# Hybrid two-layer model: gate sums laid out by block, rotary preparation moved forward, and four gated heads in flight on tiles of up to four blocks

## The diff under test

The gate sums are laid out with the block outermost, in DRAM and on chip, and come in four pieces (block 0, block 1, blocks 2 and 3, blocks 4 to 7); the distance row of tile 1 is made before the attention starts, and stored and loaded before the two large pieces. Tiles with up to four blocks (T % 8 below 4) go through functions of their own without hardware loops, with four heads in flight: each head has a quarter of E, A and AT and one bank of scores, and its clamp is written into the diagonal block of E. Of the rotary preparation, two groups of transposes, four projections and four rotations stand in the end of the first feed-forward network, and two rotations behind the last residual's statistics. VectorE splits only head groups 0 and 1 (of four) of batch 0, one after the other; GpSimd splits groups 2 and 3 while the plan runs. GpSimd's fills of the stacks and its addition of the output bias move, the tiles of batch 1 are rotated two at a time from step 2 to 5, and the butterfly factors come later.

```diff
-POOL_FACTORS = {2: 1, 4: 1, 6: 1, 7: 1, 8: 1, 9: 1, 10: 1, 11: 1, 12: 1, 13: 2, 14: 3, 15: 3}
+POOL_FACTORS = {6: 1, 7: 2, 8: 2, 9: 2, 10: 2, 11: 2, 12: 2, 13: 2, 14: 1, 15: 1}
...
-        GB = BIG[:, 16384:24576].rearrange("p (h s) -> p h s", h=H)
+        GB = BIG[:, 16384:24576].rearrange("p (j h s) -> p j h s", j=NI, h=H)
...
-        sums = nc.dram_tensor("sums", (H, NT, P), F32, kind="Internal").ap()
-        GB_CHUNKS = [(0, 1), (1, NI)]
+        sums = nc.dram_tensor("sums", (NT, H, P), F32, kind="Internal").ap()
+        GB_CHUNKS = [(0, 1), (1, 2), (2, 4), (4, NI)]
...
+        SMALL = 4
+        quarter = lambda t, h: t[:, (h % 4) // 2, BANK * (h % 2):BANK * (h % 2) + BANK]
+        small_wt = lambda h: WT[:, (h % 4) // 2, P * (h % 2):P * (h % 2) + P]
...
+        def qk_bank(T):
+            return T % 4 if T < NI else (6, 7, 0, 1)[T % 4]
...
+                rows = sums[NI * b + lo:NI * b + hi, :, :].rearrange("(o t) h p -> o (t h p)", o=1)
+                sp.dma_start(GB[:, lo:hi].rearrange("p j h s -> p (j h s)"),
+                             rows.broadcast_to([P, (hi - lo) * H * P])).then_inc(gb_ready[chunk], 16)
...
             store_distances(0)
             sp.wait_ge(gr_ready, 1)
-            sp.dma_start(sums.rearrange("h t p -> (h t) p"), GR).then_inc(gr_stored, 16)
+            sp.dma_start(sums.rearrange("t h p -> (t h) p"), GR).then_inc(gr_stored, 16)
             sp.wait_ge(gr_stored, 16)
             sums_everywhere(0, 0)
             load_distances(0)
-            for chunk in range(1, len(GB_CHUNKS)):
+            store_distances(1)
+            sums_everywhere(0, 1)
+            load_distances(1)
+            for chunk in range(2, len(GB_CHUNKS)):
                 sums_everywhere(0, chunk)
-            for T in range(1, NT):
+            for T in range(2, NT):
                 store_distances(T)
                 load_distances(T)
                 if T == NI:
...
+            def small_scores(T, h):
+
+                n = P * (T % NI + 1)
+                mm(bank(h % 4, n), XNT[:, P * T:P * T + P], KZ[:, h, 0:n], start=True, stop=True).then_inc(scores_ready, 1)
+
+            def small_transposes(T, h):
+                bk, use = tr_use(T, h // 2, h % 2, 0)
+                pe.wait_ge(weighted, T * H + h + 3)
+                pe.wait_ge(tr_ev[bk], use + 1)
+                for j in range(T % NI + 1):
+                    last = nc.tensor.transpose(bank(4 + bk)[:, P * j:P * j + P], quarter(A, h)[:, P * j:P * j + P], ident)
+                last.then_inc(tr_psum[bk], 1)
+
+            def small_values(T, h):
+                bk, use = tr_use(T, h // 2, h % 2, 0)
+                pe.wait_ge(tr_ev[bk], use + 2)
+                for j in range(T % NI + 1):
+                    last = mm(bank(6 + T % 2, D), quarter(AT, h)[:, P * j:P * j + P], V[:, j, h * D:h * D + D],
+                              start=False, stop=False, skip_group_check=True)
+                last.then_inc(values_done, 1)
+
+            def attend_small(b):
+
+                late = []
+                for h in range(4):
+                    small_scores(b * NI, h)
+                for T in range(b * NI, b * NI + SMALL):
+                    if T >= 2:
+                        pe.wait_ge(x_ready[1], T - 1)
+                    mm(bank(6 + T % 2, D), XNT[:, P * T:P * T + P], ident, start=True, stop=False, skip_group_check=True)
+                    for h in range(H):
+                        small_transposes(T, h)
+                        if h < 4:
+                            small_scores(T, h + 4)
+                        elif T % NI < SMALL - 1:
+                            small_scores(T + 1, h - 4)
+                        elif h in (5, 7):
+                            scores(T + 1, 0, (h - 5) // 2)
+                        late.append((T, h))
+                        if len(late) > 2:
+                            small_values(*late.pop(0))
+                for T, h in late:
+                    small_values(T, h)
+
             for b in range(NB):
                 prep_wait(pe, (b + 1) * NPREP)
-                for i in range(NI):
+                attend_small(b)
+                for i in range(SMALL, NI):
                     attend(b * NI + i)
+
+            def project(T):
+                pe.wait_ge(xt_ready[2], T // GROUP + 1)
+                if T == 0:
+                    pe.wait_ge(b_load, 32 + 80)
+                if T in (2, 3):
+                    pe.wait_ge(xt_ready[2], T - 1)
+                elif 4 <= T < NI:
+                    pe.wait_ge(qk_ready, T - 3)
+                elif T == NI:
+                    pe.wait_ge(x_ready[2], NT)
+                elif NI + 2 <= T < NI + 4:
+                    pe.wait_ge(qk_ready, T - NI + 3)
+                elif T >= NI + 4:
+                    pe.wait_ge(qk_raw, T - NI - 3)
+                mm(bank(qk_bank(T), 2 * D), XNT[:, P * T:P * T + P], BWQ, start=True, stop=True).then_inc(qk_psum, 1)
...
+                    if f == 0 and p == NT // 2 + 1:
+                        for T in (2, 3):
+                            project(T)
                     if p >= 2:
                         down(p - 2)
+                    if f == 0 and p == NT // 2:
+
+                        pe.wait_ge(h_ready, NT // 2)
+                        for g in range(2):
+                            ln_transposes(2, g, 2 + g, XN)
+                        for T in (0, 1):
+                            project(T)
 
             ffn(0)
...
+                for T in (4, 5):
+                    project(T)
+                ln_transposes(2, 2, 4, XN)
+                for T in range(6, NI + 4):
+                    project(T)
+                ln_transposes(2, 3, 5, XN)
+                for T in range(NI + 4, NT):
+                    project(T)
...
@@ -962,9 +1041,12 @@
                     if kind in ("kT", "q1T", "q2T"):
                         if kind == "kT":
 
-                            pe.wait_ge(parts_ready[0], 2)
-                            if b == 1:
-                                pe.wait_ge(parts_ready[1], 1)
+                            if u == 0:
+                                pe.wait_ge(parts_first, 2)
+                            elif u == 1:
+                                pe.wait_ge(parts_second, 1)
+                            else:
+                                pe.wait_ge(parts_pool, min(u - 1, 3))
                         if kind == "q2T":
 
                             pe.wait_ge(maxrow_ready, NC * u + e[2] + 1)
...
+            def small_decay(T, h):
+                n, i = T * H + h, T % NI
+                if n >= 4:
+                    act.wait_ge(weighted, n - 1)
+                act.wait_ge(clamp_ready, n + 1)
+                e = quarter(E, h)
+                if i > 0:
+                    nc.scalar.activation(e[:, 0:P * i].rearrange("p (j s) -> p j s", j=i), GB[:, 0:i, h, :], ACT.Exp,
+                                         bias=GT[:, h + T * H:h + T * H + 1], scale=-1.0)
+                diag = e[:, P * i:P * i + P]
+                nc.scalar.activation(diag, diag, ACT.Exp, scale=-1.0).then_inc(decay_ready, 1)
+
+            def small_evac(T, h):
+                n, bk = T * H + h, h % 2
+                if n >= 4:
+                    act.wait_ge(values_done, n - 1)
+                act.wait_ge(tr_psum[bk], h // 2 + halves_before(T) + 1)
+                w = P * (T % NI + 1)
+                nc.scalar.copy(quarter(AT, h)[:, 0:w], bank(4 + bk, w)).then_inc(tr_ev[bk], 1)
 
...
+                for h in range(4):
+                    small_decay(b * NI, h)
+                for T in range(b * NI, b * NI + SMALL):
+                    for h in range(H):
+                        if h < 4:
+                            small_decay(T, h + 4)
+                        elif T % NI < SMALL - 1:
+                            small_decay(T + 1, h - 4)
+                        elif h >= 6:
+                            decay(T + 1, 0, h - 6)
+                        small_evac(T, h)
+                for i in range(SMALL, NI):
...
+                    if f == 0 and p == NT // 2:
+                        for g in range(2):
+                            evac_xt(2, g, 2 + g)
...
+                def raw(T):
                     act.wait_ge(qk_psum, T + 1)
-                    nc.scalar.copy(QK[:, T, :], bank(QK_BANK[T % 4], 2 * D)).then_inc(qk_raw, 1)
+                    nc.scalar.copy(QK[:, T, :], bank(qk_bank(T), 2 * D)).then_inc(qk_raw, 1)
+
+                evac_xt(2, 2, 4)
+                for T in range(NI, NI + 4):
+                    raw(T)
+                evac_xt(2, 3, 5)
+                for part in range(3):
+                    act.wait_ge(part_done, part + 1)
+                    for n in range(len(QPART)):
+                        if QPART[n] == part:
+                            last = nc.scalar.copy(stack_dest(QST, 0, n), stack_piece(part, 0, 0))
+                    if part < 2:
+                        for T in range(NI + 4 + 2 * part, NI + 6 + 2 * part):
```

(199 more changed lines are left out.)

77 lines of the change are left out of this document (10 added, 67 removed).

## The program it belongs to

```python
def _L0_attn_a_ref(x, ...):                      # gated attention, 8 heads of 128
    q, k, v = x @ Wq.T, x @ Wk.T, x @ Wv.T       # each (b, t, H, 128)
    g = -jax.nn.softplus(x @ Wg.T + bg)
    lam = jax.nn.softplus((x @ Wdl.T).reshape(b, t, H, 12) + Lparam[None, None])
    G = jnp.cumsum(g, axis=1)
    scores = jnp.einsum('bthd,bshd->bhts', q, k) * scale
    decay = jnp.exp(jnp.where(mask, Gh[:, :, :, None] - Gh[:, :, None, :], -jnp.inf))
    lamw = jnp.einsum('bthl,tsl->bhts', lam, lvl_oh)   # lvl: log2 class of the distance t - s
    y = jnp.einsum('bhts,bshd->bthd', scores * decay * lamw, v).reshape(b, t, H * HD)
    return layer_norm(y @ Wo.T + x)

def _L0_attn_b_ref(x, Wq, Wkv, Wout, bout):      # rotary attention, 16 heads of 8
    q, kv = rotary(split(x @ Wq)), rotary(split(x @ Wkv))
    attn = jax.nn.softmax(jnp.einsum('bmd,bnd->bmn', q * SCALE, kv), axis=-1)
    return merge(jnp.einsum('bij,bjd->bid', attn, kv)) @ Wout + bout

x = x + _L0_attn_a_ref(_layernorm(x), ...)
x = x + _L0_ffn_ref(_layernorm(x), ...)          # blockwise FP4 quantisation, 128 -> 352 -> 128
x = x + _L0_attn_b_ref(_layernorm(x), ...)
x = x + _L0_ffn_ref(_layernorm(x), ...)
...                                              # the four layers of L1
```

## Baseline

| | us |
|---|---|
| median of 3 runs | 1220.67 (1219.98 to 1220.91) |
| the profiled execution's own time | 1219.19 |
| its span | 1217.4 |
| TensorE busy | 1020.5 (84%) |
| VectorE busy | 958.1 (79%) |
| ScalarE busy | 651.9 (54%) |
| GpSimd busy | 512.7 (42%) |

### One profiled run, no edit

How to read it: one execution, slowest core, us unless ns; L and a number is a source line. 1 busy time by engine, 2 the same in 40 slices (tenths; PEclk the granted TensorE clock), 3 DMA queues, 4 the chain that set the end, 5 groups by cost and what they waited for, 6 DMA issues and landing times. The chain is left out here.

```text
span 1217.4 us, 19888 instructions
## 1 busy us (share of the span) xinstructions
PE 1020.5 (84%) x6123; PEld 595.3 (49%) x6123; DVE 958.1 (79%) x2438; ACT 651.9 (54%) x1083; POOL 512.7 (42%) x748
## 2 busy tenths in 40 slices
PE   6768989997888996575699999999999966688968
PEld 5356777754666875353322222222222234566756
DVE  5358999827999963896799999989999839878462
ACT  3534555523544553232437888987888941364443
POOL 1135544303555431356624455533537614603331
PEclk9979999998999998886559999999999987999979
DMA  6663322243333202000000000000011100000001
GB/s 177 149 186 114 107 70 70 73 135 104 104 108 100 70 1 65 0 1 1 0 1 19 1 18 19 19 35 19 18 52 53 36 24 1 1 1 1 1 1 36
DMA packets 53416, 60.53 MB, mean 50 GB/s; under 512 B 2091, under 2 KB 48083, under 8 KB 53333
## 3 DMA queue, kind: packets, MB, share of 16 engines
q1 hardware_dynamic: 53332, 59.51, 15.8%
HBM read 40.56 MB, written 18.94 MB: 49 GB/s over the span
## 5 line engine op out<-in xcount | busy, mean ns | idle before, releaser
L1950 DVE TENSOR_REDUCE BIG<-PS 128x1 f32<-128x512 f32 x512 | 319.3, 684 | 27.0 <-PE PS L991 25.5
L1447 ACT ACTIVATE MID<-PS 128x1024 f32<-128x1024 f32 x193 | 191.9, 1025 | 35.9 <-PE PS L1001 34.2
L2183 POOL TENSOR_TENSOR MID<-MID 128x256 f32<-128x256 f32 (+1 forms) x128 | 103.4, 810 | 239.8 <-ACT MID L1332 204.0
L991 PE MATMUL PS<-MID 64*128 64x512 bf16 x512 | 165.5, 404 | 6.8 <-DVE BIG L1950 2.7
L1329 ACT ACTIVATE MID<-BIG,GT 128x128 f32 (+13 forms) x112 | 81.1, 724 | 135.6 <-DVE MID L1745 135.1
L775 PE MATMUL PS<-BIG,XNT 128*128 (+4 forms) x384 | 150.9, 505 | 2.5 <-DVE BIG L1814 1.4
L804 PEld LDWEIGHTS PS<-BIG,MID 128*128 128x128 f32 x1152 | 141.9, 196 | 15.3 <-issue 8.4
L804 PE MATMUL PS<-BIG,MID 128*128 (+1 forms) x1152 | 144.9, 281 | 0.5 <-ACT MID L1346 0.3
L794 PE MATMUL PS<-CST,MID 128*128 128x128 f32 x576 | 89.6, 284 | 47.1 <-DVE MID L1777 46.2
L1001 PE MATMUL PS<-MID 64*128 64x512 bf16 x512 | 125.2, 386 | 2.8 <-ACT MID L1447 2.1
L991 PEld LDWEIGHTS PS<-MID 64*128 64x128 bf16 x512 | 38.3, 94 | 172.0 <-DVE BIG L1950 148.9
(11 more groups left out here) (303 smaller groups left out, 1943.7 us busy)
## 6 DMA issues: line engine op xcount, KB each, us to landing
skew<-MID SPq DMA_DIRECT2D x16, 1024.0 KB, 4.7
MID<-skew SPq DMA_DIRECT2D x16, 1024.0 KB, 5.5
BIG<-sums SPq DMA_DIRECT2D x2, 3584.0 KB, 28.2
MT<-in_L_ffn_up_weights SPq DMA_DIRECT2D x5, 512.0 KB, 3.9
NW<-in_L_ffn_down_weights SPq DMA_DIRECT2D x5, 512.0 KB, 3.7
NW<-in_L_ffn_up_weights SPq DMA_DIRECT2D x4, 512.0 KB, 3.6
MT<-in_L_ffn_down_weights SPq DMA_DIRECT2D x4, 512.0 KB, 3.5
skew<-CST SPq DMA_DIRECT2D x2, 512.0 KB, 4.4
```

What stands on the lines that cost most here:

```text
L991: mm(d_bank(D_AT[e]), Q1T[u % 2][rows, h // 2, P * i:P * i + P], KT[u % 2][rows, h // 2, BANK * c:BANK * c + BANK], start=True, stop=True) ...
L1447: nc.scalar.activation(PSLOT[n % NP], slot, ACT.Exp).then_inc(a_left, 1)
L1950: nc.vector.reduce_max(MX[:, u % 2, i, h, c:c + 1], d_bank(n), AX.X).then_inc(d_left, 1)
L2183: ptt(E[:, k, c:c + w], E[:, k, c:c + w], WN[:, T % 2, bass.ds(h, 1), 256 - w:256].rearrange("p o s -> p (o s)"), ALU.mult).then_inc(ew_re ...
```

## Forecast, written ahead of the run

It took VectorE's chain ahead of the rotary plan and the gated attention's DMA waits as limits: 1220.7 - 23 - 8 - 3 = 1186.7 us, predicted as 1187, with 1176 to 1203 holding it 8 times in 10.

## Timing with the edit

The kernel now needs 3.7% less time.

| | us |
|---|---|
| before, median of 4 runs | 1220.33 (1219.46 to 1220.91) |
| changed kernel, median of 4 runs | 1175.51 (1173.40 to 1177.56) |
| ratio after / before | 0.9633, 95% interval 0.9614 to 0.9652 |
| the profiled execution's own time, and its span | 1177.56, 1175.8 |

The change saves 44.8 us by the medians and 41.6 us between the two traces (1217.4 to 1175.8).

The account below looks back on a forecast made before the run.

Parts of the forecast that it names:

- chain from the last residual to the first row maximum: VectorE and its hand-overs between first feed-forward network and rotary plan: first maximum starts near 580 instead of 605.6, 25 us saved.
- last residual, counted from the attention's end: End of the first feed-forward network: the last residual may come late, so 2 us are taken off the 25.
- start of the gated attention, up to tile 8: First three tiles' DMA waits for distance weights: tile 0 some 4 us earlier, tile 1 right behind, 8 us in all.
- four heads in flight in the second batch, tiles 8 to 12: Small tiles of batch 1, VectorE already busy 27.62 of 30 us: four heads in flight bring perhaps 3 us.
- tile 2's distance row wait behind 3 MB of gate sums: Start of the gated attention: tile 2's row still queues behind 3 MB, within the estimate of 8 us in all.
- The sum that missed: Ahead of the first maximum: statistics 1.7, rotations 2.8, normalisation 1.5, rotations 2.8, both head groups 9.5, so it starts near 580.
- GpSimd as the limit, the route to slower: Rotary plan waits on GpSimd in steps 1 to 5, losing about 45 us, giving 1232 us; slower has chance 0.03.
- rows of maxima that come a few us late: Rotary plan: the work moved to GpSimd may hold back maxima rows by a few us.

## Afterwards

### Why the forecast had the direction and missed the size

The kernel went from 1220.33 to 1175.51 us; 1187 was forecast, with 1176 as the lower bound. The main cause of the gain is that the chain on VectorE between the last residual of the first feed-forward network and the first row maximum of the rotary plan shrank from 45.2 to 16.7 us. The second cause is the start of the gated attention: the attention ended 13.6 us earlier. Term by term, in us:

| | forecast | between the two traces |
|---|---|---|
| chain from the last residual to the first row maximum | 25 | 28.6 |
| last residual, counted from the attention's end | -2 | 0.6 |
| start of the gated attention, up to tile 8 | 8 | 14.5 |
| four heads in flight in the second batch, tiles 8 to 12 | 3 | -0.2 |
| rest of the attention | 0 | -0.7 |
| the rotary plan, from first to last row maximum | 0 | -1.3 |
| what follows | 0 | 0.1 |
| sum | 34 | 41.6 |

The medians differ by 44.8 us; the 3.2 us more are the distances of the two profiled executions from their medians. Three steps of the forecast failed. At the start of the attention it let tile 2's distance row wait behind 3 MB of gate sums, which did not happen (6.5 us too little). It summed the chain too long and took 2 us off for a late residual that came early (6.2 us too little). And it credited four heads in flight in the second batch with a gain that the traces do not have (3.2 us too much); that its 11 us for the attention came near the 13.6 is luck, as the first and the third offset each other.

**The chain ahead of the rotary plan: right in mechanism, forecast at 23 us with the residual and measured at 29.2.** The forecast said that six rotations go into waits of VectorE, that the normalisations no longer run beside GpSimd's fills, and that only two of four head groups are split ahead of the plan. Each was shown by taking it back alone:

- With the projections and rotations behind the feed-forward network again the kernel took 1183.4 us, 7.9 more, and waits of 5.51 and 2.08 us on VectorE were back.
- With GpSimd's fills at their old size and place behind the inverse deviation it took 1179.7 us, 4.2 more. The four normalisations took 5.95 us instead of 1.11 and ended 0.15 us behind the second fill.
- With VectorE splitting all four groups it took 1186.0 us, 10.5 more, and from the last residual to the first maximum it was 27.2 us instead of 16.7.

These add up to 22.6 of the 28.6 us, measured one at a time; that they add up when taken together is not shown. The third takes in the wait of 5.05 us ahead of the first maximum in the kernel before: splitting and wait were 18.0 us there and are 8.6 now, since VectorE splits the second group while the first is transposed. The other 6.0 us were not taken back by a run. The trace of the kernel before has them in two places ahead of and in the first rotation:

```profile
573.13 4.50 POOL L2273 TENSOR_TENSOR X<-X,BIG 128x2048 f32<-128x2048 f32 x1
573.89 0.42 DVE L1910 TENSOR_TENSOR BIG<-PS,BIG 128x256 f32<-128x256 f32 x1 [3.24 <-PE PS L950]
...
574.75 3.16 DVE L1914 TENSOR_TENSOR BIG<-BIG 128x256 f32<-128x256 f32 x1
```

VectorE waited 3.24 us for the first projection, since TensorE transposed the last group, just normalised, before it projected any tile; now the first tiles are projected earlier. And the last step of that rotation took 3.16 us beside GpSimd's addition of the bias (4.50 us), 2.7 more than the 0.42 of the same step later. The forecast names neither, though its sum leaves both out.

The sum that missed: the forecast let the first maximum start 19.7 us behind the residual, and it starts 16.7 us behind it. The two head groups took 8.6 us and not 9.5, the normalisation 1.0 and not 1.5, and the rotations 5.3 and not 5.6; most of the rest is rounding up to 580. The gain was then rounded down from 25.6 to 25 and cut by 2 us for a residual that might come late. It did not: relative to the attention's end it came 0.6 us earlier, because the four rotations fit in the 5.99 us that VectorE had waited.

The Trainium skill, page "SBUF — State Buffer", section "Who interferes with whom", says that VectorE and GpSimd share one pair of ports, that tensor_scalar in a two-port mode needs it, and that the engine that comes second is blocked for the other's whole instruction. The trace agrees: with the fills put back the normalisations, tensor_scalar from and to on-chip memory, ended with GpSimd's fills (556.59 and 556.44). The four steps of the rotation behind them kept their 0.41, 0.27, 0.28 and 0.43 us beside a fill of 1.40 us, also the last of them, whose inputs are both on chip; it was slowed beside the bias addition and not beside a fill.

**The start of the gated attention: 14.5 us by tile 8 for 8, and for another reason.** The forecast credited the order (tile 1's row ahead of the large gate pieces) and let tile 2's row queue behind 3 MB. The failed step is that queue: the 3 MB, issued at 50.05 us, had landed by 62.9 (7.9 us for 1024 KB and 12.1 for 2048 KB), before tile 2's row was stored at 66.5, and the row went to DRAM in 5.2 us. The change also made each partition's share of a piece one contiguous run, where the layout by head has eight (512 B each for one block); the forecast left that out. With the layout by head put back alone, the queue was there: tile 2's row took 13.3 us to DRAM, the kernel 1197.6 us, 22.1 more, and the attention ended 8.7 us later than before the change. With the order and the two pieces of before put back, and the layout by block kept, it took 1187.3 us, 11.8 more, and the attention ended 4.4 us earlier than before the change. So neither is the cause alone: the layout is what lets the early row pay. Tile 0 no longer waits for its weights either, which had come at 60.15 us; for that either of the two was enough, as it started at 57.20 with the old layout and at 56.98 with the old order.

What the layout made faster is above all the smallest pieces. By head, the first 512 KB, in runs of 512 B, landed after 15.1 us in the first batch and 13.5 in the second; by block after 4.4 us or less. The 3584 KB by head landed after 30.0 and 26.3 us, but most of that was the wait behind the first piece. In the second batch it landed 13.2 us behind that piece, and by block, in the run with the old two pieces, 8.6 us. While it moved in the first batch, the engines were busy all the time (the last two columns are their share and GB/s):

```profile
56.00:64.00 8.00, 2.46 (x10) 2.17 (x10) 2.88 (x15) 2.03 (x7) 3.08 (x4) 0.57 1.00 308
```

The order of the change splits off a second piece of one block, which by head is another 512 KB in runs of 512 B, ahead of tile 1's row; it landed at 72.8 us and tile 1's row at 75.7. This fits the loss with the new order and the old layout; no run took that piece alone away. Both runs kept four heads in flight. TensorE's granted clock from 55 to 115 us was 0.83 before and is 0.97 now, with 38.6 and 48.6 us of it busy; what that is worth was not separated.

The Trainium skill, page "DMA: Bandwidth & Descriptors", section "Why a DMA increments its semaphore by 16 and not by 1", says that one descriptor moves one contiguous run of the last dimension. The packets of the trace fit it: in the kernel before 492 packets carried 0.25 MB from 44 to 50 us, 0.5 KB each, and 157 carried 0.56 MB from 60 to 62 us, 3.6 KB each, the lengths of the runs. Why the short runs were so slow was not separated.

**Four heads in flight: forecast to bring 3 us in the second batch, brought nothing there.** From tile 8 to tile 12 the lead over the kernel before went from 14.5 to 14.3 us. The forecast took VectorE's 27.62 busy us of 30 as the limit. By the waits in the traces, what ends last ahead of tiles 2, 3, 9, 10 and 11 is the trip of the distance row: made during the tile ahead, 5.2 us to DRAM and 6.0 us back at tile 2, so that a tile starts 14 to 19 us behind the other and the faster heads wait longer for it. No run made the trip shorter. With two heads in flight everywhere the kernel took 1179.6 us, 4.1 more by the medians and 0.4 by the two profiled executions; tile 1 started 3.2 us later and tile 8 as early as with four. That there is a gain is shown by the medians; whether it is nearer 4 or 0.4 us is not.

**GpSimd as the limit, the route to slower: not seen.** The forecast priced it at 1232 us, and beside its sum it allowed for rows of maxima that come a few us late. From first to last row maximum GpSimd's busy time rose from 170.7 to 206.5 us, and the stretch from 351.3 to 352.6 us. TensorE waited 6.3 us for the rows of maxima in it, for 5.6 before. The splitting found room in GpSimd's waits for VectorE's maxima, 170.8 us before and 133.7 after.

### What to carry to other kernels

Look for what stands on one engine between two phases, and for the waits that engine has just ahead of it: moving work into a wait of 5.99 us, cutting the first unit to what the next phase's first step needs, and keeping GpSimd's long fills away from VectorE's normalisations were each worth 4 to 10 us here. When a change alters the layout of a transfer, its old duration is no estimate of the new one: look at the length of its contiguous runs, and take off what it waited behind earlier transfers. And ask for each faster stage what ends last there: four heads in flight met a round trip through DRAM, for which the tiles then waited.

### What the runs showed of the hardware that was not expected

- A broadcast of 512 KB from DRAM to 128 partitions took 4.8 us (median of four) with 4 KB in one run for each partition, and 20.1 us as eight runs of 512 B; the first of them, issued at 39 us in both kernels with no other gate sums ahead of it, took 4.4 and 14.9 us. The two kernels are the changed one and the same with the layout by head. From 44 to 50 us, while that first piece was still coming by head, the DMA engines moved 42 GB/s at a mean busy share of 0.25 (the last two columns; ahead of them is TensorE's granted clock):

```profile
44.00:50.00 6.00, 6.00 (x16) 2.65 (x15) 3.00 (x9) 3.79 (x4) 1.72 (x2) 1.00 0.25 42
```

  By block it had landed, and in the same stretch the next transfers, tile 1's row in runs of 1 KB among them, moved at 308 GB/s and 0.97:

```profile
44.00:50.00 6.00, 6.00 (x16) 2.65 (x15) 2.88 (x9) 3.66 (x4) 1.72 (x2) 1.00 0.97 308
```

  In the kernel before, the same 42 GB/s stood at a share of 0.56. With the short runs the 16 engines were idle for a good part of the time, so it was not the rate of all of them that set the time. What did was not measured.
- The queue of the issuing engine can be held as well: 13.0 us for the two large pieces by head, 1.06 us by block. It is not the layout alone: 3584 KB by head held it for 7.16 us in the first batch and 0.58 in the second, where one transfer fewer stood ahead of it.
- Four normalisations of 128x128 that take 1.11 us took 5.95 and 6.51 us beside fills by GpSimd, and twelve copies of 1.72 us took 3.35. An addition of two on-chip tiles took 0.43 us beside a fill, as without one, and 3.16 us beside an addition by GpSimd.
